# Feed-forward attention: the products with v one step later, the rows scaled by VectorE

### What is the reference?

```python
CAP = int(4096 * 0.125)                      # 512 tokens, 16 heads of 64, D = 1024
_, idx = jax.lax.top_k(x @ w_router, CAP)
x_sel = jnp.take_along_axis(x, idx[:, :, None], axis=1)
h = rmsnorm(x_sel, g1)
qkv = (h @ W_qkv.T).reshape(Bq, CAP, 3, H, HD)
q, k, v = jnp.moveaxis(qkv, 2, 0)
att = jnp.einsum('bqhd,bkhd->bhqk', q, k) / math.sqrt(HD)
att = jnp.where(jnp.triu(jnp.ones((CAP, CAP), bool), 1), -jnp.inf, att)
att = jax.nn.softmax(att, axis=-1)
o = jnp.einsum('bhqk,bkhd->bqhd', att, v).reshape(Bq, CAP, Dq)
x_attn = o @ W_out.T                          # then the gated MLP on x_sel + x_attn
```

### What does the change do?

The product with v of a step moves one iteration later on TensorE, behind the turn of the following step; the loops of TensorE and ScalarE get one more iteration. The scaling of the rows of E leaves GpSimd, where it was one instruction for both heads with the reciprocals broadcast, and goes to VectorE, right after the reciprocal (with a wait for it), as one tensor_scalar in place for each head. No buffer is added.

```diff
--- before.py
+++ after.py
@@ -530,12 +530,6 @@
                 e.wait_ge(*of("attnT mm", r, n - 1))
             po_done(e.tensor_tensor(attn_sb[:], sm_sb[:], over(srec_sb[:]), ALU.mult), "attn", r, n)
 
-        def scale_E(e, r, j):
-            w = 128 * (j % 4 + 1)
-            e.wait_ge(*of("f rec", r, j))
-            po_done(e.tensor_tensor(E_sb[j % 4][:, :, 0:w], E_sb[j % 4][:, :, 0:w],
-                                    frec_sb[j % 4][:].unsqueeze(2).to_broadcast([128, 2, w]), ALU.mult), "E", r, j)
-
         def cast_weights(e, piece):
 
             if piece < 8:
@@ -606,9 +600,6 @@
                 if n == 30:
                     gather_rows(e, 1, last_x)
             barrier(e, "gpsimd", "feed forward")
-            for r in range(R):
-                for j in range(NF):
-                    scale_E(e, r, j)
             barrier(e, "gpsimd", "second")
             scale_kv(e, 1, 0)
             for n in range(NCH):
@@ -764,7 +755,7 @@
 
             for a in range(2):
                 copy_qk(0, a)
-            for j in range(NF + 3):
+            for j in range(NF + 4):
                 if j < NF:
                     w = 128 * (j % 4 + 1)
                     e.wait_ge(*of("f max", r, j))
@@ -778,8 +769,8 @@
                                 "f exp", r, j)
                     if j % 4 < 2 and j // 4 + 1 < NP:
                         copy_qk(j // 4 + 1, j % 4)
-                if j >= 3 and (j - 3) % 4 == 3:
-                    hp = (j - 3) // 4
+                if j >= 4 and (j - 4) % 4 == 3:
+                    hp = (j - 4) // 4
                     ac_copy(e, ("oT", r, hp), oT_sb[:, hp, :], pb[1], ("oT mm", r, hp))
             for qb in range(NCAP):
                 e.wait_ge(*of("z", r, qb, 1))
@@ -1086,10 +1077,13 @@
                                             pbW[1 + j % 2][:].rearrange("p (i c) -> p i c", i=2)[:, :, 0:w],
                                             axis=AX.X, op=ALU.max, negate=True), "f max", r, j)
                 if 1 <= j <= NF:
+                    w, fr = 128 * ((j - 1) % 4 + 1), frec_sb[(j - 1) % 4]
                     e.wait_ge(*of("f exp", r, j - 1))
-                    if j >= 5:
-                        e.wait_ge(*of("E", r, j - 5))
-                    dv_done(e.reciprocal(frec_sb[(j - 1) % 4][:], fsum_sb[(j - 1) % 4][:]), "f rec", r, j - 1)
+                    dv_done(e.reciprocal(fr[:], fsum_sb[(j - 1) % 4][:]), "f rec", r, j - 1)
+                    e.wait_ge(*of("f rec", r, j - 1))
+                    for i in range(2):
+                        E = E_sb[(j - 1) % 4][:, i, 0:w]
+                        dv_done(e.tensor_scalar(E, E, fr[:, i:i + 1], None, ALU.mult), "E", r, j - 1)
                 if j >= 3:
                     jj = j - 3
                     kb = jj % 4 + 1
@@ -1442,14 +1436,15 @@
             f_v(e, r)
             for a in range(2):
                 f_qk(e, r, 0, a)
-            for j in range(NF + 3):
+            for j in range(NF + 4):
                 if j < NF:
                     f_scores(e, r, j)
                     if j % 4 < 2 and j // 4 + 1 < NP:
                         f_qk(e, r, j // 4 + 1, j % 4)
-                if j >= 3:
+                if 3 <= j < NF + 3:
                     f_turn(e, r, j - 3)
-                    f_out(e, r, j - 3)
+                if j >= 4:
+                    f_out(e, r, j - 4)
             e.wait_ge(*of("wout", r))
             e.wait_ge(*of("oT", r, NP - 1))
             for qb in range(NCAP):
```

### Where does the old version spend its time?

How to read it: one execution, slowest core, us unless ns; L and a number is a source line. 1 busy time by engine, 2 the same in 40 slices (tenths; PEclk the granted TensorE clock), 3 DMA queues, 4 the chain that set the end, 5 groups by cost and what they waited for, 6 DMA issues and landing times.

```text
span 2153.4 us, 67507 instructions; the slowest of 8 cores (2119.5 to 2153.4 us)
## 1 busy us (share of the span) xinstructions
PE 1520.7 (71%) x26864; PEld 894.3 (42%) x27040; DVE 1058.8 (49%) x1891; ACT 941.7 (44%) x1917; POOL 402.3 (19%) x378
## 2 busy tenths in 40 slices
PE   0047877787886762666899666994987888787772
PEld 0025544555554441233344333442655555455450
DVE  2537756676775544233212333111655665575573
ACT  1215545676664551143210433111656566556562
POOL 0002223322213330133000330000212122212211
PEclk9999988899998885776999877997999999999995
DMA  9941485453324343511435212403022231231333
GB/s 197 213 116 26 69 80 91 99 120 65 49 43 83 90 92 111 191 40 40 153 107 186 93 40 103 152 30 98 4 90 50 97 106 51 90 115 38 102 106 114
DMA packets 187953, 201.15 MB, mean 93 GB/s; under 512 B 108288, under 2 KB 132352, under 8 KB 187520
## 3 DMA queue, kind: packets, MB, share of 16 engines
q1 hardware_dynamic: 110752, 154.10, 22.9%
q0 software_dynamic: 76896, 42.71, 12.5%
HBM read 188.67 MB, written 69.75 MB: 120 GB/s over the span
## 4 chain that ended last, share of the span: by engine, by line
PE 60%; issue 14%; ACT 9%; DVE 7%; DMA 4%; SPq 3%; POOL 1%; DVEq 0%; another core or an unknown queue 0%; ACTq 0%; POOLq 0%
PE pbW L1167 16%; PE pbW L1184 11%; PE pbW L1295 5%; PE pbW L1215 5%; ACT AR L634 4%; PE pbW L1387 4%; PE pbW L1473 4%; PE pbW L1488 4%; PE pbW L1478 4%; PE pbW L1175 3%; SPq L352 2%; DVE AR L966 1%; PE pbW L1375 1%; ACT AR L756 1%; DMA xnb_dram<-AR 1%
## 5 line engine op out<-in xcount | busy, mean ns | idle before, releaser
L634 ACT ACTIVATE AR<-pbW 128x512 bf16<-128x512 f32 (+2 forms) x1107 | 606.7, 603 | 588.5 <-PE pbW L1175 277.4
L1167 PE MATMUL pbW<-AR 64*64 64x64 bf16 (+1 forms) x18272 | 484.3, 204 | 215.4 <-issue 92.2
L1167 PEld LDWEIGHTS pbW<-AR 64*64 64x64 bf16 x18272 | 407.3, 113 | 360.7 <-issue 357.5
L966 DVE TENSOR_TENSOR AR<-pbW,AR 128x512 bf16<-128x512 f32 x384 | 264.9, 690 | 388.9 <-ACT AR L634 258.1
L1184 PE MATMUL pbW<-AR 128*64 128x512 bf16 x2048 | 299.4, 416 | 29.2 <-DMA AR<-xnb_dram 17.4
L521 POOL TENSOR_TENSOR AR<-AR,na_sb 128x512 bf16<-128x512 bf16 x64 | 66.5, 1039 | 1018.6 <-DVE AR L946 797.1
L536 POOL TENSOR_TENSOR AR<-AR,frec_sb 128x256 bf16<-128x256 bf16 (+1 forms) x64 | 80.1, 1252 | 397.0 <-DVE frec_sb L1092 397.0
L1184 PEld LDWEIGHTS pbW<-AR 128*64 128x64 bf16 x2048 | 103.6, 116 | 117.5 <-issue 59.7
L1215 PE MATMUL pbW<-AR 128*128 128x512 bf16 x460 | 114.5, 390 | 26.0 <-DVE AR L957 13.2
L1295 PE MATMUL pbW<-AR 128*128 128x512 bf16 x494 | 123.5, 394 | 11.1 <-issue 5.5
L1175 PE MATMUL pbW<-id_bf,AR 64*64 64x64 bf16 x3040 | 85.5, 196 | 42.5 <-POOL AR L531 17.4
(11 more groups left out here) (112 smaller groups left out, 1776.4 us busy)
## 6 DMA issues: line engine op xcount, KB each, us to landing
AR<-x SPq DMA_DIRECT2D x64, 512.0 KB, 6.2
AR<-w12b_dram SPq DMA_DIRECT2D x44, 512.0 KB, 3.3
y<-AR SPq DMA_DIRECT2D x32, 512.0 KB, 3.4
AR<-wqkvb_dram SPq DMA_DIRECT2D x12, 1024.0 KB, 9.5
w12b_dram<-w POOLq DMA_DIRECT2D x22, 512.0 KB
xnb_dram<-AR SPq DMA_DIRECT2D x32, 256.0 KB
s_dram<-AR SPq DMA_DIRECT2D x32, 256.0 KB, 4.6
AR<-w3b_dram SPq DMA_DIRECT2D x4, 2048.0 KB, 11.1
```

The costliest lines, as they stand in the source:

```text
L634: ac_done(e.activation(out, in_, AF.Copy), *label)
L966: dv_done(e.tensor_tensor(after, NU_B[:, :, 1, :], before, ALU.add), "U", r, n, li)
L1167: inst = e.matmul(out[half(i), hp], lhsT[half(i), hp, :], rhs[half(i), hp], start=first and hp in starts, stop=True, skip_group_check=True ...
```

### How fast was the old version?

| | before |
|---|---|
| time, median of 3 runs (lowest to highest) | 2161.56 us (2160.63 to 2168.06) |
| profiled execution, its own time | 2154.91 us |
| its span, slowest core (range of the cores) | 2153.4 us (2119.5 to 2153.4) |
| PE, DVE, ACT, POOL busy in the span | 1520.7, 1058.8, 941.7, 402.3 us |
| mean granted TensorE clock, slowest core | 0.894 |

### Did it help?

Change in run time: -3.8%.

| | before | after |
|---|---|---|
| time, median of 4 runs (lowest to highest) | 2163.51 us (2160.63 to 2168.06) | 2087.11 us (2079.72 to 2169.17) |
| profiled execution, its own time | 2154.91 us | 2079.72 us |
| span of the slowest core (range of the cores) | 2153.4 us (2119.5 to 2153.4) | 2078.2 us (2049.7 to 2078.2) |
| mean granted TensorE clock, slowest core | 0.894 | 0.910 |
| feed-forward layers of both batch rows, first scores to last product with W3 (the last weight of the MLP), range of the eight cores | 549.7 to 556.9 us | 477.6 to 478.5 us |

The ratio is 0.9617, 95% interval [0.9583, 0.965]: faster by 3.8%, about 83 us. Two of the four runs after (2091.93 and 2169.17 us) were disturbed, with one die longer than the other at a lower granted clock, and don't enter the ratio, which rests on 2079.72 and 2082.28 us.

What follows compares the result with a forecast made beforehand. No engine was full; the order bound: TensorE's product with v waited for VectorE's copy, queued behind a reduction. The terms -76 + 20 - 8 = -64 us gave 2098 us, between 2068 and 2126.

Steps and rivals of the forecast that it cites:

- The wait ahead of the product goes, -76 us: Attention, both batch rows: TensorE's idle time before the product with v, waiting for VectorE's copy, goes: 76.4 us.
- VectorE's two passes come back, +20 us: Attention on VectorE: two scaling passes over E per step, 32 us; hidden in projection iterations, about 20 us return in others.
- The clock, -8 us: Projections at some 0.45 us a matmul: a TensorE that pauses less may get the higher clock more often, saving 8 us.
- GpSimd's 80 us were hidden: Attention: GpSimd's 80.1 us were already hidden, so taking them away gives nothing by itself.
- The way to the other side: Attention: VectorE's slow scaling and its waits for exponentials stretch every iteration and eat the gain; time about 2175 us.

### Why was the prediction right, and where its terms were off?

The main cause of the measured outcome is the order: TensorE's product with v no longer stands right behind VectorE's copy of the same step. With this alone the feed-forward layers (first scores to last product with W3) took 471 us in place of 550 to 557; with the scaling moved as well, 478. The gain has two parts. TensorE's idle time in the attention of both batch rows fell from 82.5 to 36.6 us, and its busy time for the same matmuls from 164.5 to 131.1 us, because the granted clock rose, from a mean of 0.72 and 0.74 in the two rows to 0.92 and 0.93.

The forecast was 2098 us, between 2068 and 2126; measured were 2087 us in the median, and the ratio, 0.9617, puts it near 2081. It forecast a saving of 64 us and the runs show about 83, of which 72 to 79 lie in the feed-forward layers, where the attention is. The mechanism was right, but the total was helped by luck: the waits were taken 10 to 14 us too large and the clock 23 to 25 us too small, and a part of the two errors cancels.

- **The wait ahead of the product goes, -76 us: mostly right, oversized.** It fell from 76.4 to 26.0 us, by 50. What stays is in two places. In one iteration of each head pair the chain of reduction (0.96), reciprocal, scaling (0.48) and copy (0.68 us) is still longer than what TensorE has to do, and mostly 0.95 us of idle time are left. And 12.6 us are now waits for ScalarE's copy of the finished head pair, 8.9 of them in four waits at the ends of the two rows; the forecast didn't name this wait. What VectorE still costs, it had as the +20, in two iterations of four and not in one. The two terms together, -56, compare with 42 to 46 us less idle time.
- **VectorE's two passes come back, +20 us: right in the work, too high on the path.** Their busy time was forecast as 32 us by the rate of the copy, and is 33. With the scaling moved alone, in the old order, they cost 20 us (wait ahead of the product 96.6 in place of 76.4 us, time 1.4% longer). Behind the new order they cost 7 us, the difference between 471 and 478 us. That they hide in the two iterations of four with a projection was right: there the waits of the old order stayed at 0.75 and 0.88 us, and in the two others they grew from 1.39 and 1.70 to 1.99 and 2.37 us.
- **The clock, -8 us: the mis-sized term.** The step said that a TensorE that pauses less may get the higher clock somewhat more often. It measured 31 to 33 us, four times as much: eight projection matmuls now take 1.90 us nearly everywhere, where before the change most took 2.6 to 3.5 and some 1.90. That this is the clock, and that it follows from what TensorE does in the pauses, was shown by filling them: in the old order, with a part of the pause ahead of each product taken up by matmuls that nobody reads, the granted clock was 0.95 to 0.96 and the kernel 1.4% faster, its feed-forward layers 26 to 35 us shorter. Whether shorter pauses or more work did it stays open.
- **GpSimd's 80 us were hidden: right.** With GpSimd still scaling in the new order TensorE's turns waited 1.0 us for it in one batch row, and the feed-forward layers were the shortest of all.
- **The way to the other side**, each iteration stretched by slow passes on VectorE, did not come: a pass took 252 to 350 ns, a head pair 9.9 us in the steady state where it had taken 14.2 to 17.1. The passes run faster per element than the copy's rate taken for them: (350 - 252) ns over 384 more elements are 0.26 ns each, with some 220 ns fixed, while the copy out of PSUM took 685 ns for 1024 elements and 284 for 256, 0.52 ns each. The Trainium skill, "VectorE: DVE Perf Modes", section "The perf-mode tier table", puts a bf16 tensor_scalar in SBUF in the 4x mode and one with a PSUM operand at 2x at most. The trace agrees: at the 0.96 GHz which the page gives, 0.26 ns is four elements per cycle and 0.52 ns two.

### What carries over to other kernels?

When an engine's program puts a consumer right behind a producer on a busy in-order engine, let it consume the step before; look whether the wait ahead of it really ends with that engine, and for what is queued there. Where a granted clock below 1 stands beside such a wait, price the wait twice: once as idle time, and once as what TensorE's other work would gain if the clock of that stretch rose, read from the same matmul at both levels. Work that a slower engine already hides is best left there: moving it here cost 7 us of a gain of about 80.

### What did the runs show of the hardware?

TensorE's granted clock was 0.72 to 0.74 over attention stages in which it was busy two thirds of the time and no wait ahead of the product was longer than 2.33 us. The timelines show both levels: 1.90 us for eight matmuls of 512 columns (2.4 GHz), and 3.19 us for seven in a row (1.2 GHz). With these waits partly filled the mean was 0.95 to 0.96. After the change the clock was 1.00 in the middle of the stage; at its end, behind a stretch with a wait of 2.09 us in which TensorE was busy 2.62 of 6 us, it was 0.50. The Trainium skill, "TensorE: Matmul & The Clock Gate", Part 1, says that a monitor sets the clock to one of these two levels by how busy the engine has been recently. The traces agree in this: the mean of 0.72 lies over matmuls at either level, and it rose when the pauses were filled with work. The loss also differed from core to core, 549.7 to 556.9 us for the same stage before, and this spread was nearly gone after, 477.6 to 478.5 us.

VectorE's reduction of 1024 elements took 1.21 us with GpSimd scaling beside it for the first 0.67 us (order changed alone: reduction from 951.76 us, GpSimd from 951.39 to 952.43) and 1.217 us in the mean with GpSimd idle (full change). Its copy of 1024 elements took 0.67 us with GpSimd beside two thirds of it and 0.685 us in the mean with GpSimd idle. No slowdown of these two instructions, which read PSUM, was to be seen here.
